# Transposing half of a position table on TensorE and moving the other half's projection behind the first group

## The diff under test

The transposed table is loaded for tiles 4 to 7 only. For tiles 0 to 3 TensorE transposes the plain rows of the table through the identity (`turn_pe`), ScalarE copies the result into `peT`, and `project_pe` goes on from there. As the plain rows aren't centred, the weights are: B's columns get their mean over the model dimension subtracted (on GpSimd), and the means of all 160 columns come from one accumulated product. The identity has a load of its own ahead of the rest of the constants; the rows of tiles 0 to 3 are loaded where their transposed tiles were; tiles 4 to 7 come behind the second group's inputs, and all four are projected after `scan(2)`. Where the projections of tiles 4 and 5 stood, 14 products of constants are put. The two splits into a rounded part and its rest (`r_x`, `w_x`) become one instruction on all partitions each, with a column of 0 and -1 as the factor, and the clips of the decays change their order.

```diff
@@ -98,7 +98,7 @@
     HALVES = TILES // TPG
     DC = D // P
     RG = NS + BLK
-    WARM, WARM_MORE = 7, 3
+    WARM, WARM_MORE, WARM_ON = 7, 3, 14
     assert D == 512 and F <= BLK - 1 and TILES == 2 * TPG
     def tiles(g):
@@ -150,7 +150,8 @@
         wc_sb = sb("wc_sb", [P, 2 * D])
         W4, CT = wc_sb[:, 0:D], wc_sb[:, D:2 * D]
         w_x = sb("w_x", [P, D], F32R)
-        w_mean = sb("w_mean", [P, BLK])
+        col_mean = sb("col_mean", [P, RG])
+        lo_rows = sb("lo_rows", [P, 1])
         r_x = sb("r_x", [P, RG], F32R)
         rate = sb("rate", [P, 1])
         t_row = sb("t_row", [P, TOK])
...
@@ -272,6 +274,10 @@
             return bank[(3 if k < TPG else 5) + k % 2][:, 0:RG]
+        def ps_turn(k):
+
+            return bank[2] if k % 2 == 0 else bank[7]
+
         def own(g):
             return slice(h_index(g, 0), h_index(g, 0) + tiles(g))
@@ -291,7 +297,8 @@
                              x_nat[a * GT:b * GT, :].rearrange("(g c p) f -> p g c f", p=P, c=TPG)).then_inc(ld_xn[part], 16)
             def load_peT(n):
-                sp.dma_start(peT[:, 2 * n:2 * n + 2, :, :], peT_in[:, 2 * n:2 * n + 2, :, :]).then_inc(ld_peT[n], 16)
+                mine = slice(TPG + 2 * n, TPG + 2 * n + 2)
+                sp.dma_start(peT[:, mine, :, :], peT_in[:, mine, :, :]).then_inc(ld_peT[n], 16)
             def load_pe(n):
                 sp.dma_start(pe_sb[:, 2 * n:2 * n + 2, :],
@@ -299,21 +306,20 @@
             sp.dma_start(lam_sb[:, :], lam).then_inc(ld_lam, 16)
             sp.dma_start(BW[:, :, :], bw).then_inc(ld_bw, 16)
-            load_peT(0)
+            sp.dma_start(k_sb[:, C_IDENT:C_NTRI], consts[:, C_IDENT:C_NTRI]).then_inc(ld_ident, 16)
+            load_pe(0)
             sp.dma_start(xr[:, 0, :], x_rep[:, 0:GT]).then_inc(ld_xr[0], 16)
-            load_peT(1)
-            sp.dma_start(k_sb[:, :], consts).then_inc(ld_k, 16)
+            load_pe(1)
+            sp.dma_start(k_sb[:, C_NTRI:C_END], consts[:, C_NTRI:C_END]).then_inc(ld_k, 16)
             sp.dma_start(x_in[:, 0, :, :], x_nat[0:GT, :].rearrange("(c p) f -> p c f", p=P)).then_inc(ld_xn[0], 16)
             sp.dma_start(cls_sb[:, :], cls).then_inc(ld_cls, 16)
             sp.dma_start(wc_sb[:, :], wc).then_inc(ld_wc, 16)
-            load_pe(0)
             load_x(1, (1, 2))
-            load_peT(2)
-            load_pe(1)
+            load_peT(0)
+            load_pe(2)
+            load_peT(1)
+            load_pe(3)
             sp.dma_start(wf_sb[:, :, :], wf).then_inc(ld_wf, 16)
-            load_peT(3)
-            load_pe(2)
-            load_pe(3)
             load_x(2, (2, G))
@@ -372,9 +378,11 @@
             g_.memset(ones_bf[:, :], 1.0)
-            pool.wait_ge(ld_bw, 16)
-            g_.tensor_copy(BW2[:, :, 0:NS], BW[:, :, 0:NS])
-            g_.tensor_scalar(BW2[:, :, NS:RG], BW[:, :, NS:RG], 2.0, None, ALU.mult).then_inc(w_doubled, 1)
+            pool.wait_ge(mean_copied, 1)
+            g_.tensor_tensor(BW2[:, :, 0:NS], BW[:, :, 0:NS], col_mean[:, 0:NS].unsqueeze(1).to_broadcast([P, DC, NS]), ALU.subtract
+                             ).then_inc(b_centred, 1)
+            pool.wait_ge(w_centred, 1)
+            g_.tensor_scalar(BW2[:, :, NS:RG], W4T[:, :, 0, :], 2.0, None, ALU.mult).then_inc(w_doubled, 1)
             g_.memset(w2_low[:, :, P:GE], 0.0)
             g_.memset(w3_rows[:, :, :], 0.0).then_inc(ffn_zeroed, 1)
             g_.memset(feat_rows[:, :, :].bitcast(F32), 0.0).then_inc(rows_zeroed, 1)
@@ -440,14 +448,16 @@
             for n in range(HALVES):
                 mine = slice(TPG * n, TPG * (n + 1))
-                act.wait_ge(clip_done, 2 * n + 1)
+                act.wait_ge(clip_done, n + 1)
                 a.activation(weight[:, mine, :], weight[:, mine, :], ACT.Exp).then_inc(decay_exp, 1)
-                act.wait_ge(clip_done, 2 * n + 2)
+            for n in range(HALVES):
+                act.wait_ge(clip_done, HALVES + n + 1)
                 a.activation(ratio[:, GT * n:GT * (n + 1)], ratio[:, GT * n:GT * (n + 1)], ACT.Exp, scale=-1.0).then_inc(decay_exp, 1)
-                if n == 0:
-
-                    act.wait_ge(ld_xr[0], 16)
-                    a.copy(xT[:, 0, :], xr[:, 0, :]).then_inc(first_hi, 1)
+
+            def copy_turned(k):
+
+                act.wait_ge(peT_turned, k + 1)
+                a.copy(peT[:, k, :, :], ps_turn(k)[:, :].rearrange("p (c t) -> p c t", c=DC)).then_inc(peT_copied, 1)
             def copy_pe(k):
@@ -499,19 +509,22 @@
                 after(act, spread_ready, n - 1)
                 a.copy(selT[:, 0:TPG, :], ps_sel[0:SLOTS, :].rearrange("p (c t) -> p c t", t=P)).then_inc(selT_copied, 1)
+            copy_turned(0)
+            act.wait_ge(ld_xr[0], 16)
+            a.copy(xT[:, 0, :], xr[:, 0, :]).then_inc(first_hi, 1)
+            copy_turned(1)
             copy_pe(0)
+            copy_turned(2)
             copy_pe(1)
+            copy_turned(3)
+            copy_pe(2)
+            copy_pe(3)
             act.wait_ge(ones_ready, 1)
             a.activation(root_of_one[:, :], mean_ones[:, 0:1], ACT.Sqrt)
-            copy_pe(2)
-
             act.wait_ge(cls_step, 3)
             a.activation(cls_sd[:, :], cls_ve[:, :], ACT.Sqrt).then_inc(cls_root, 1)
-            copy_pe(3)
             sqrt1(1)
-            for k in range(TPG, TPG + 2):
-                copy_pe(k)
             act.wait_ge(ld_wf, 16)
             a.copy(w_feat[:, :, :], wf_sb[:, :, :]).then_inc(wf_hi, 1)
@@ -525,8 +538,10 @@
                     square(g, 1)
                     square(g, 2)
                     square(g, 3)
+                    copy_pe(TPG)
                     square(g, TPG)
                     sqrt2(g)
+                    copy_pe(TPG + 1)
                     copy_pe(TPG + 2)
                     copy_pe(TPG + 3)
                     scale_out(g, range(tiles(g)))
@@ -572,6 +587,8 @@
         def _(dve):
             v = nc.vector
             v.memset(mean_ones[:, :], 1.0 / D).then_inc(ones_ready, 1)
+            for q in range(NB):
+                v.memset(lo_rows[BLK * q:BLK * (q + 1), :], -float(q % 2))
             v.memset(ones5[:, :], 1.0)
             v.memset(feat[:, :, NFEAT - 1:NFEAT].bitcast(F32), 1.0)
@@ -597,34 +614,30 @@
             dve.wait_ge(ld_step, 3)
             clip(0)
-
-
-            dve.wait_ge(w_mean_ready, 1)
-            v.reduce_sum(w_mean[:, :], bank[6][:, 0:DC * BLK].rearrange("p (c f) -> p f c", c=DC), axis=AX.X).then_inc(w_mean_sum, 1)
-            dve.wait_ge(w_mean_sum, 1)
-            v.tensor_tensor(W4T[:, :, :, :], BW[:, :, NS:RG].unsqueeze(2).to_broadcast([P, DC, NB, BLK]),
-                            w_mean[:, :].unsqueeze(1).unsqueeze(1).to_broadcast([P, DC, NB, BLK]), ALU.subtract
-                            ).then_inc(w_centred, 1)
-
+            clip(1)
             dve.wait_ge(t_ready, 1)
             clip_turned(0)
-            clip(1)
+
+
+            dve.wait_ge(mean_ready, 1)
+            v.tensor_copy(col_mean[:, :], bank[6][:, 0:RG]).then_inc(mean_copied, 1)
+            dve.wait_ge(mean_copied, 1)
+            v.tensor_tensor(W4T[:, :, :, :], BW[:, :, NS:RG].unsqueeze(2).to_broadcast([P, DC, NB, BLK]),
+                            col_mean[:, NS:RG].unsqueeze(1).unsqueeze(1).to_broadcast([P, DC, NB, BLK]), ALU.subtract
+                            ).then_inc(w_centred, 1)
             clip_turned(1)
+            dve.wait_ge(decay_exp, 2)
+            v.tensor_scalar(weight[:, :, :], weight[:, :, :], 1e6, 1.0, ALU.mult, ALU.min).then_inc(weight_ready, 1)
             dve.wait_ge(first_hi, 1)
             v.tensor_tensor(xT[64:P, 0, :], xr[64:P, 0, :], xT[64:P, 0, :].bitcast(F32), ALU.subtract).then_inc(first_split, 1)
-            dve.wait_ge(decay_exp, 1)
-            v.tensor_scalar(weight[:, 0:TPG, :], weight[:, 0:TPG, :], 1e6, 1.0, ALU.mult, ALU.min).then_inc(weight_ready, 1)
             dve.wait_ge(r_ready, 1)
             v.tensor_copy(r_x[:, :], bank[5][:, 0:RG]).then_inc(r_part, 1)
             dve.wait_ge(r_part, 1)
-            for r in (slice(BLK, 2 * BLK), slice(3 * BLK, P)):
-                v.tensor_tensor(r_x[r, :], bank[5][r, 0:RG], r_x[r, :].bitcast(F32), ALU.subtract).then_inc(r_split, 1)
-            dve.wait_ge(decay_exp, 3)
-            v.tensor_scalar(weight[:, TPG:TILES, :], weight[:, TPG:TILES, :], 1e6, 1.0, ALU.mult, ALU.min).then_inc(weight_ready, 1)
+            v.scalar_tensor_tensor(r_x[:, :], r_x[:, :].bitcast(F32), lo_rows[:, 0:1], bank[5][:, 0:RG], ALU.mult, ALU.add).then_inc(r_split, 1)
             def cls_mean():
@@ -870,8 +883,7 @@
             dve.wait_ge(ld_wc, 16)
             v.tensor_copy(w_x[:, :], W4).then_inc(w_hi, 1)
             dve.wait_ge(w_hi, 1)
-            for r in (slice(BLK, 2 * BLK), slice(3 * BLK, P)):
-                v.tensor_tensor(w_x[r, :], W4[r, :], w_x[r, :].bitcast(F32), ALU.subtract).then_inc(w_split, 1)
+            v.scalar_tensor_tensor(w_x[:, :], w_x[:, :].bitcast(F32), lo_rows[:, 0:1], W4, ALU.mult, ALU.add).then_inc(w_split, 1)
```

(57 more changed lines are left out.)

## The program it belongs to

```python
h = einsum('bsf,fd->bsd', x, W) + pe          # x: (16, 1024, 29), pe: (1024, 512) sine table
h = concat([cls_tok, h], axis=1)
u = layernorm(h) @ B.T                        # B: (128, 512), state of 128
h = h + (cumsum(u * inv_decay_t, axis=1) * decay_t) @ C.T   # a decaying recurrence along the tokens
z = layernorm(h)
h = h + ffn(z)                                # nibble decoding and a 3-layer pipeline, for active tokens
```

## The kernel as it stood

| what | value |
|---|---|
| median of 3 runs | 93.93 us |
| lowest, highest | 93.87, 103.92 us |
| profiled execution's own time | 94.41 us |
| span of its slowest core (core 1) | 92.5 us |
| spans of the cores | 87.3 to 92.5 us |
| PE, DVE, ACT, POOL busy | 73.6, 61.1, 42.9, 26.5 us |
| chain that ended last, by engine | PE 34%, DVE 25%, DMA 14%, SyncE's queue 11% |
| its largest line | DMA into peT, 14% |
| granted TensorE clock (tenths) in slices of 2.31 us from 11.6 us | 9 6 5 5 8 8 5 9 9 |
| HBM read | 7.46 MB |

### Its profile

One profiled execution on the slowest core, in us unless ns is written; L12 is line 12 of the kernel. 1 busy time (PEld: TensorE's weight loads), 2 busy tenths in 40 slices (PEclk: granted clock), 3 DMA queues, 4 the chain that ended last, 5 costly groups with the idle time before them and its releaser, 6 DMA issues.

```text
span 92.5 us, 1421 instructions; the slowest of 8 cores (87.3 to 92.5 us)
## 1 busy us (share of the span) xinstructions
PE 73.6 (80%) x377; PEld 53.4 (58%) x377; DVE 61.1 (66%) x306; ACT 42.9 (46%) x95; POOL 26.5 (29%) x60
## 2 busy tenths in 40 slices
PE   5955903999399997698999999899997899999100
PEld 5744904999398571487465875475534576756000
DVE  0299439622833679989999798997998289700600
ACT  5122068011015048057977694377953979043000
POOL 5073000029100939105795313501343031000000
PEclk9999996558859999999999999999999999999985
DMA  1998899999999951000000000091001900299130
GB/s 35 157 143 108 149 335 338 295 159 232 240 213 381 303 135 12 1 0 1 0 4 0 7 4 0 0 385 70 4 0 51 399 3 11 109 372 342 31 67 11
DMA packets 10349, 11.81 MB, mean 128 GB/s; under 512 B 4638, under 2 KB 6430, under 8 KB 10336
## 3 DMA queue, kind: packets, MB, share of 16 engines
q1 hardware_dynamic: 10336, 11.66, 46.7%
HBM read 7.46 MB, written 4.20 MB: 126 GB/s over the span
## 4 chain that ended last, share of the span: by engine, by line
PE 34%; DVE 25%; DMA 14%; SPq 11%; issue 9%; ACT 4%; DVEq 1%
DMA peT<-in_peT 14%; PE bank L1076 8%; PE bank L1044 4%; SPq L306 4%; DVE h L740 3%; DVE terms L834 3%; PE bank L1075 3%; PE bank L1133 3%; ACT o_sb L469 3%; PE bank L1119 2%; DVE first_hit L764 2%; DVE state_in L710 2%; PE bank L1124 2%; PE bank L1058 2%; DVE rs L691 2%
## 5 line engine op out<-in xcount | busy, mean ns | idle before, releaser
L1076 PE MATMUL bank<-wc_sb,stateT 128*128 128x512 f32 x32 | 16.3, 591 | 0.0
L469 ACT ACTIVATE o_sb<-h,h_sum 128x512 f32<-128x512 f32 x17 | 12.2, 717 | 7.6 <-DVE h L740 7.6
L1044 PE MATMUL bank<-BW,peT 128*128 128x160 f32 x64 | 13.7, 382 | 2.3 <-DMA peT<-in_peT 2.3
L1044 PEld LDWEIGHTS bank<-BW,peT 128*128 128x128 f32 x64 | 12.6, 255 | 2.6 <-issue 2.6
L477 ACT ACTIVATE o_sb<-h,out_bias,out_scale 128x512 f32<-128x512 f32 x17 | 12.4, 803 | 2.0 <-POOL out_bias L414 2.0
L740 DVE SCALAR_TENSOR_TENSOR h<-bank,pe_sb 128x512 f32<-128x512 f32 x16 | 11.0, 685 | 1.7 <-PE bank L1076 1.6
L1058 PE MATMUL bank<-pe_u,k_sb 128*128 128x160 f32 x32 | 7.5, 340 | 3.6 <-DVE r_x L625 3.6
L1075 PE MATMUL bank<-w_x,xT 128*128 128x512 f32 x16 | 9.3, 578 | 1.1 <-DVE h L740 0.8
L1058 PEld LDWEIGHTS bank<-pe_u,k_sb 128*128 128x128 f32 x32 | 5.8, 215 | 5.4 <-issue 5.2
L386 POOL TENSOR_SCALAR xT<-xr 128x512 fp32r<-128x512 f32 x3 | 4.5, 1490 | 13.9 <-DMA xr<-in_x_rep 13.9
L432 POOL TENSOR_SCALAR sel<-k_sb,slot_of 128x80 fp32r<-128x80 f32 x13 | 6.2, 495 | 7.1 <-DVE slot_of L818 7.1
(11 more groups left out here) (146 smaller groups left out, 147.4 us busy)
## 6 DMA issues: line engine op xcount, KB each, us to landing
out<-o_sb SPq DMA_DIRECT2D x3, 1024.0 KB
peT<-in_peT SPq DMA_DIRECT2D x4, 512.0 KB, 11.9
pe_sb<-in_pe SPq DMA_DIRECT2D x4, 512.0 KB, 15.2
out<-o_sb SPq DMA_DIRECT2D x1, 640.0 KB
xr<-in_x_rep SPq DMA_DIRECT2D x2, 256.0 KB, 10.1
wc_sb<-in_wc SPq DMA_DIRECT2D x1, 512.0 KB, 8.8
xr<-in_x_rep SPq DMA_DIRECT2D x1, 512.0 KB, 17.5
BW<-in_bw SPq DMA_DIRECT2D x1, 320.0 KB, 3.9
```

The source lines that it names most:

```text
L469: a.activation(o_sb[:, i, :], h1[:, i, :], ACT.Square, bias=h_sum[:, i:i + 1], scale=-float(D), accum_out=h_sq[:, i:i + 1]).then_inc(h_squ ...
L1044: ins = t.matmul(ps_pe(k), peT[:, k, c, :], BW2[:, c, :], start=(c == 0), stop=(c == DC - 1))
L1076: t.matmul(ps_h[i % 2][:, :], stateT[:, g % 2, c * P:(c + 1) * P], CT, start=False, stop=True).then_inc(h_ready, 1)
```

## A guess before measuring

One chain was taken to bound the front: landed tables, TensorE's projections, first embeddings, norm, group 1's recurrence at 29.29 us. Gains 2.9 - 0.5 + 0.5 - 1.0 = 1.9 us, plus 0.5 us for the slowest core, gave 91.5 us, range 88.8 to 95.0.

## On the chip

Slower: a run takes 5.9% more time than it did.

The change made the kernel slower: 98.94 us median (98.34 to 99.66) against 93.93 us, a ratio of 1.059 with a 95% interval of 1.0504 to 1.0677. The profiled execution took 98.34 us; its slowest core (core 3) spans 96.5 us, and the eight cores 93.2 to 96.5 us. Executions in which the cores of one die ran at a lower clock are left out of all ratios; where that leaves too few for a ratio, single times are given, and the stages of the traces carry the reading.

What follows compares the result with a forecast made beforehand.

Steps and rivals of the forecast that it cites:

- given back later: 1.0 us: Behind group 1: four projections instead of two, 2.4 us more TensorE, over half absorbed by idle, plus a ScalarE copy; costs 1.0 us.
- The copy on ScalarE that the prediction had named as a price: Before group 1's last square: a copy that ScalarE makes there, counted within the 1.0 us given back later.
- credited the move with 2.9 us: Ahead of group 1's recurrence: moving tiles 4 and 5's projections behind group 1 removes a wait, about 2.9 us.
- let the transposed rows about pay for themselves: Front, four tiles: two or three projections save 1.2 us each, about paying transposes and copies; 0.5 us gain counted.
- The 14 products of constants: Gap before group 1's transposes: fillers take about 3.5 us during VectorE's 3 to 4 us norm; cost up to 0.5 us.
- 28 passes at 0.14 us: The 14 filler products before group 1's transposes, counted as 28 passes at 0.14 us, about 3.5 us in all.
- The strongest way to the other side: Front: late loads idle TensorE 2 to 3 us, then half clock; 4 plus 3 us against 2.9 saved, about 97 us.

## Looking back

### Why the prediction was wrong

The prediction was 91.5 us, faster by 2.4 us; measured were 98.94 us, slower by 5% (a ratio of 1.059).

*The step that failed is "given back later: 1.0 us".* The prediction let the two projections that land behind group 1 (2.4 us of TensorE) cost 1.0 us, since idle time there would absorb more than half. Measured on the slowest cores it was 3.09 + 1.02 + 3.40 + 1.39 us, 8.9 us in four stages, and 9.2 us with the small changes of the stages in front of them and behind (+0.58 and -0.28).

- The first 3.09 us, between the second group's transposes and the first count, are TensorE's. With four projections there instead of two this stage is 7.90 us at full clock against 6.02, so 1.9 of the 2.4 us count; the other 1.2 us are half clock at 33.7 to 37.1 us, most of it in the first projection (2.34 us). The copy on ScalarE that the prediction had named as a price has none: with the copy moved behind the square the stage stayed at 7.90 us, and the times at 99.0 us.
- The next 1.02 us are a collision. ScalarE scales group 1's five output tiles behind the copy of the last projection, so it began them 1.11 us ahead of the count instead of 1.73, and its root for the third group came 0.4 us later (3.14 us behind the count instead of 2.73); this is read from the traces, no run moved these copies alone. VectorE's last instruction on that root so began 0.03 us behind a GpSimd instruction of 1.26 us, instead of 0.23 us ahead of it, and took 1.25 us instead of 0.16.
- The 3.40 us are TensorE's clock. It waited 0.98 us for the tiles that depend on this root, where before it had worked without a gap, and then ran at half clock (1.2 instead of 2.4 GHz) for up to 7 us on seven of eight cores.

*The main cause of the measured outcome* is thus the place of the two projections behind group 1, and within it the chain from collision to wait to half clock. With the two projections put back in their old place and all else as changed, the kernel took 93.18 us, a ratio of 0.985 to the kernel before, where the whole change has 1.059. The move alone, on the kernel before, took 96.66 us against 93.69 to 94.78 and showed the same stages. With four products of constants in the wait of 0.98 us, and the collision left as it is, the stage behind it fell from up to 15.7 to 12.5 us on all cores, and the time to 96.06 us. With one wait on GpSimd, so that VectorE went first, and nothing else changed, both stages came back on all cores (6.24 to 5.2 us, up to 15.7 to 12.5 us) and the time was 95.38 us. In that kernel the stage with four projections stays longer than before (7.90 to 9.47 us against 6.02), with half clock in it on five cores, and so does the one from group 1's recurrence to the second group's transposes (7.88 to 10.82 us against 7.55 to 8.64).

*The gain in front came, but not from where the prediction took it.* It credited the move with 2.9 us, as the two projections stood in front of group 1's transposes and waited for their load, and let the transposed rows about pay for themselves. The recurrence started 4.88 us earlier on the slowest core (29.29 to 24.41 us) and 3.2 us in the mean. With the two projections put back alone it started at 23.1 to 24.9 us, against 23.6 to 24.6 us with the move: behind transposed rows and a shorter queue of loads they ended within 0.7 us of the scaled tiles, so there was almost no wait left to save. On the kernel before, where there is one, the move alone did bring the recurrence forward, to 21.4 to 25.8 us. The two savings do not add up. The 14 products of constants in the old place of the two projections cost little, as their 3.37 us ended 0.3 us behind the scaling that they waited out. Two sums of the prediction do not come out (28 passes at 0.14 us are 3.9 us, not 3.5, and its way to the other side gives 98 us, not 97); neither changes this account.

*The strongest way to the other side* that the prediction had named, TensorE idle in the front and then at half clock there, was right in its kind and wrong in its place: half clock cost the time, yet not in the front, where TensorE now worked on without a long wait, but behind a wait of one microsecond later on, in code that the change did not touch.

*What stays open:* why the clock falls a second time at 76 to 78 us on five cores (the 1.39 us). TensorE's waits there are as long as in the kernel before. With the fillers in the wait of 0.98 us it still fell at 74 to 75 us on five cores, with the GpSimd wait on none. Nor was it tried whether the half clock at 34 to 39 us on four cores hangs on one wait. It is not the length of a wait alone: ahead of the second group's transposes TensorE waited 0.5 to 1.6 us on all eight cores before the change, and half clock followed on one; after it, 1.4 to 3.3 us, and half clock followed on four. That stage also holds a meeting of VectorE and GpSimd in either kernel (on the slowest cores a VectorE instruction of 128 x 4 elements took 1.25 us before, 1.41 us after).

### What to carry to other kernels

A saving by a move counts only as far as the wait is still there once the rest of the change is in: put back alone, the two projections cost the front 0.1 us, not 2.9. Work moved out of a wait must be priced where it lands, by what TensorE itself has to do there, and not by the idle share of that stretch: 1.9 of the 2.4 us moved here were on the path. Then look for what the shift in time makes meet: a shift of 0.26 us between VectorE and GpSimd cost 1 us at once, and the wait it gave TensorE cost another 3 us in clock. When a stage that the diff does not touch changes by the same amount on all cores, look in it for one instruction that has become many times as long, and for the other engine's instruction that ends with it.

### What the runs showed of the hardware that was not expected

- A wait of TensorE of 0.98 us, in a stretch of small products, was followed by 3.5 to 7 us at half clock on seven of eight cores, although the engine was busy in them without a gap (5.00 of 5.00 us in the window from 50 us). With the same stretch filled by 1.16 us of products the clock stayed up there on all eight. Over all traces of this case half clock followed on 30 of 32 cores with this wait (four kernels) and on none of 32 without it (the kernel before, the one with the projections put back, the one with the fillers and the one with the GpSimd wait). A wait elsewhere was not always followed by it: 0.5 to 1.6 us ahead of the second group's transposes in the kernel before, on one core of eight.
- A VectorE instruction of 128 x 4 elements took 1.25 us instead of 0.16 us beside a GpSimd instruction with two inputs that had begun 0.03 us earlier, and a copy of 128 x 128 took 2.08 us instead of 0.23 us beside one of 2.33 us; each ended within 0.1 us of it. Beside a GpSimd instruction with one input (1.50 us) a VectorE instruction of the same 128 x 4 elements took 0.16 us.
